# Merged scratch rows, row loads and masks on one queue, inverse roots on GpSimd, and unread matmuls in three places

### Which function is being tuned?

```python
x = x + attention(layernorm(x))         # 16 heads, 4 key/value heads, RoPE, ALiBi, tanh cap, causal
z = layernorm(x)
probs = softmax(z @ router_w.T);  top1_w, top1_idx = max(probs), argmax(probs)
w_q = clip(round(weight / 0.5), -1, 1) * scale[:, None]
for e in range(32):
    y = z @ (w_q * mask[e]).T
    out = where(top1_idx == e, y * top1_w, out)
x = x + out
```

### What was edited?

Four things are changed. (1) The two scratches become one whose row holds normed row, gate, numbers and x1 (1028 floats); batch 0's rows are put together in `early_rows` by two DMAs, batch 1's last `add_out` writes x1 into `late_rows`. (2) SyncE's queue issues both row loads and masks: masks into 14 free buffers, then six row tiles and two masks, then one row tile and one mask per expert. (3) The square root of the four LayerNorms moves from ScalarE (then a VectorE reciprocal) to a GpSimd power of -0.5, and the copy of the third logits moves behind two norms on ScalarE. (4) TensorE gets products that nobody reads: 48 transposes before the opening norm, 2 matmuls after each projection of the drain, 8 behind the last logits, 30 behind the last ranking. Some steps of GpSimd (the bias, a rope split) and the ranking of batch 0 are placed elsewhere, and `apply_mask(0)` moves behind the scatter.

```diff
-ROW = D + 4
+ACC, X1 = D + 4, D + 4
+ROW = X1 + D
...
             # sync
-            for t in range(NT):
-                sp.dma_start(x1_back[t][:, :], x1_token_rows[:, t]).then_inc(x1_back_in[t], 16)
+            sp.wait_ge(numbered, 1)
+            sp.wait_ge(route, ROUTED[1])
+            sp.dma_start(early_rows[:, :, 0:ACC], acc[:, 0:NT, :]).then_inc(acc_copied, 16)
+            sp.dma_start(early_rows[:, :, X1:ROW], x1_token_rows).then_inc(early_in, 16)
+            load_masks(len(free[0]))
+            sp.wait_ge(acc_copied, 16)
+            load_masks(len(free[1]))
+            sp.wait_ge(bank_read, EMPTIED[JOB[(HEADS, "out", NT - 1)]])
             sp.dma_start(scale_t[:, :], scale).then_inc(scale_in, 16)
...
+            load_masks(len(free[2]))
+            sp.wait_ge(rows_sent[0], 16 * NT)
+            load_masks(len(free[3]))
+            sp.wait_ge(bank_filled, JOB[LOGITS_JOB[3]] + 1)
+            load_masks(len(free[4]))
+            def load_rows(e):
+                i = e % ROW_BUFS
+                if e >= ROW_BUFS:
+                    sp.wait_ge(y_added, e - ROW_BUFS + 1)
+                    sp.wait_ge(idx_set, e - ROW_BUFS + 1)
+                sp.dma_start(row_in[i][:, :], rows_d[e * P:(e + 1) * P]).then_inc(row_landed[i], 16)
+            sp.wait_ge(rows_sent[1], 16 * NT)
+            for e in range(ROW_BUFS):
+                load_rows(e)
+            load_masks(2)
+            for e in range(E):
+                if e + ROW_BUFS < E:
+                    load_rows(e + ROW_BUFS)
+                if loaded[0] < E:
+                    load_masks(1)
...
             # tensor
                     elif kind == "out":
                         project_out(i, h - 1, n)
+                        if h == HEADS:
+                            spin(2)
...
                         turn_logits(i, n)
+                        if n == 3:
+                            spin(8)
                     elif kind == "rk":
                         rank(i, n)
+                        if n == 2:
+                            spin(30)
...
+            for _ in range(48):
+                nc.tensor.transpose(score_ps[:, 1, 0:P], ident[:, :], ident[:, :])
+            def spin(n):
+                for _ in range(n):
+                    mm(score_ps[:, 1, 512:1024].rearrange("p (a n) -> p a n", a=4), ones_bf[:, :],
+                       ones_bf[:, :].rearrange("p (a n) -> p a n", a=1).to_broadcast([P, 4, P]), start=True, stop=True)
...
             # scalar
-            root(3, STEPS_3[1] - 5, slice(4, NT))
-            keep_logits(2)
             act.wait_ge(ln_step, STEPS_3[1])
             for a in (4, 6):
-                norm(late_rows[:, a, 0:D], acc[:, NT + a, 0:D], 3, a, l2_normed)
+                norm(late_rows[:, a, 0:D], late_rows[:, a, X1:ROW], 3, a, l2_normed)
+            keep_logits(2)
...
-            act.wait_ge(rows_sent, 16 * TILES)
-            for e in range(ROW_BUFS):
-                load_rows(e)
...
-                if 2 <= e < E - ROW_BUFS + 2:
-                    load_rows(e - 2 + ROW_BUFS)
-                    load_x1(e - 2 + ROW_BUFS)
...
             # vector
-                ln(v.reciprocal(y0, root_a))
-                ln(v.tensor_tensor(z, y0, y0, ALU.mult))
+                ln(v.tensor_tensor(z, root_a, root_a, ALU.mult))
...
             # gpsimd
+            def root(i, step, tiles=slice(0, NT)):
+                pool.wait_ge(ln_step, step)
+                p.tensor_tensor(rs[i][:, 1, tiles], rs[i][:, 0, tiles], minus_half[:, :].to_broadcast(
+                    [P, tiles.stop - tiles.start]), ALU.pow).then_inc(ln_root, 1)
...
+            for t in range(6):
+                send_row(t)
+            root(3, STEPS_3[0] - 4, slice(0, 4))
+            for t in range(6, NT):
                 send_row(t)
             pool.wait_ge(bank_filled, JOB[(HEADS, "sum", 0)] + 1)
-            p.tensor_copy(late_rows[:, :, TOKEN:ROW], tokens[:, NT:TILES, :]).then_inc(numbered, 1)
-            for t in range(NT):
-                pool.wait_ge(x1_back_in[t], 16)
-                send_x1(t, x1_back[t][:, :])
+            p.tensor_copy(late_rows[:, :, TOKEN:X1], tokens[:, NT:TILES, :]).then_inc(numbered, 1)
+            root(3, STEPS_3[1] - 4, slice(4, NT))
...
-            for t in range(NT, TILES):
-                send_x1(t, acc[:, t, 0:D])
```

More of the change, by code:

```diff
@@ L1 @@
 from contextlib import ExitStack
+import itertools
 import numpy as np
@@ L84 @@
     (L2_HEAD + 1, 6): [("r2", 6)], (L2_HEAD + 2, 0): [("r2", 7)], (L2_HEAD + 2, 1): [("lg", 1)],
-    (L2_HEAD + 2, 2): [("lt", 1)], (L2_HEAD + 2, 4): [("pick", 0)], (L2_HEAD + 2, 6): [("rk", 0), ("slots", 0)],
+    (L2_HEAD + 2, 2): [("lt", 1)], (L2_HEAD + 2, 4): [("pick", 0)], (L2_HEAD + 3, 2): [("rk", 0), ("slots", 0)],
 }
@@ L156, in w_hooks @@
     if h < HEADS - 1 and (h + 1) % (2 * REP) == 0:
-        found[2] = w_of("v", (h + 1) // REP)
+        found[3 if h == LN_HEAD + 1 else 2] = w_of("v", (h + 1) // REP)
         found[4] = w_of("v", (h + 1) // REP + 1)
@@ L169, in w_done @@
     return JOB[(batch * H + n // 2 * 2 * REP, "v", NT // 2 - 1)] + 1
-MASK_BUFS, EARLY_MASKS, ROW_BUFS, Y_BANKS, Y_BUFS = 16, 5, 6, 4, 4
+ROW_BUFS, Y_BANKS, Y_BUFS = 6, 4, 4
 def block_kernel(nc, x, w, wo, bo, cosines, sines, negslopes, reach_near, reach_far, ident_in, token_in, past_in,
-                 expert_ids_in, earlier_in, empty_rows, router, weight, scale, masks, rows_d, x1_d, x1_token_d, out):
+                 expert_ids_in, earlier_in, empty_rows, router, weight, scale, masks, rows_d, x1_token_d, out):
     ctx = ExitStack()
@@ L197, in sem @@
             return ctx.enter_context(nc.semaphore(name))
-        acc = sb("acc", [P, TILES, ROW])
+        acc = sb("acc", [P, TILES, ACC])
         ident = sb("ident", [P, P])
         ones = sb("ones", [P, 1])
+        minus_half = sb("minus_half", [P, 1])
         tokens = sb("tokens", [P, TILES, 2])
@@ L275, in block_kernel @@
         wv_lo = at(probs_end + 4096, "wv_lo", [P, 2, DC, DH], F32R)
[L277 to L284, removed]
+        early_at = e0 + 3 * 8192
+        early_rows = at(early_at, "early_rows", [P, NT, ROW])
         weight_t = at(e1, "weight_t", [P, DC * D])
@@ L288, in block_kernel @@
         place[0] = e2
+        late_rows = sb("late_rows", [P, NT, ROW])
         late_logits_t = sb("late_logits_t", [E, 512])
-        late_rows_at = place[0]
-        late_rows = sb("late_rows", [P, NT, ROW])
+        scale_t = sb("scale_t", [P, D])
         row_in = [sb(f"row_in{i}", [P, ROW]) for i in range(ROW_BUFS)]
-        x1_in = [sb(f"x1_in{i}", [P, D]) for i in range(ROW_BUFS)]
         row_t = sb("row_t", [P, 2, D])
@@ L297, in block_kernel @@
         odd = sb("odd", [P, 1])
[L298 to L307, removed]
+        after = place[0]
+        second = base + NT * ACC * 4
+        free = [[e0 + 8192 * i for i in range(3)], [base, base + 8192], [after, after + 8192, second, second + 8192],
+                [early_at + 8192 * i for i in range(4)], [e1 + 8192], [e2 + 8192 * i for i in range(4)]]
+        assert after + 2 * 8192 <= end
+        mask = []
+        for offset in itertools.chain(*free):
+            mask.append(at(offset, f"mask{len(mask)}", [P, DC * D]))
         n_masks = len(mask)
@@ L320, in block_kernel @@
         wv_landed, wv_split_hi, wv_split_lo = sem("wv_landed"), sem("wv_split_hi"), sem("wv_split_lo")
-        scale_in = sem("scale_in")
+        scale_in, halves_set = sem("scale_in"), sem("halves_set")
         ln_normed_dve, l2_normed_dve = sem("ln_normed_dve"), sem("l2_normed_dve")
@@ L338, in block_kernel @@
         route, route_exp = sem("route"), sem("route_exp")
-        x1_back_in = [sem(f"x1_back_in{i}") for i in range(NT)]
-        rows_sent = sem("rows_sent")
-        x1_sent = [sem(f"x1_sent{i}") for i in range(B)]
+        acc_copied, early_in = sem("acc_copied"), sem("early_in")
+        rows_sent = [sem(f"rows_sent{i}") for i in range(B)]
         weight_in, weight_step = sem("weight_in"), sem("weight_step")
@@ L344, in block_kernel @@
         row_landed = [sem(f"row_landed{i}") for i in range(ROW_BUFS)]
-        x1_landed = [sem(f"x1_landed{i}") for i in range(ROW_BUFS)]
         weighted, idx_set = sem("weighted"), sem("idx_set")
@@ L417, in _ @@
                     load_wo(h)
-                for u in (1, -1, 2, 4):
+                for u in (1, -1, 2, 3, 4):
                     if u in hooks and hooks[u] + 1 < NW:
@@ L425, in _ @@
                     sp.dma_start(rows_d[some], empty_rows).then_inc(rows_cleared, 16)
-                    sp.dma_start(x1_d[some], empty_rows[:, 0:D]).then_inc(rows_cleared, 16)
                 if h == H + 1:
@@ L439, in _ @@
             sp.wait_ge(x1_stored, 16)
-            for t in range(NT):
-                sp.dma_start(x1_back[t][:, :], x1_token_rows[:, t]).then_inc(x1_back_in[t], 16)
-            sp.dma_start(scale_t[:, :], scale).then_inc(scale_in, 16)
[L443 to L459, removed]
+            sp.wait_ge(numbered, 1)
```

(116 more changed lines are left out.)

16 lines of the change are left out of this document (1 added, 15 removed).

### Where does the old version spend its time?

How to read it: one execution, slowest core, us unless ns; L and a number is a source line. 1 busy time by engine, 2 the same in 40 slices (tenths; PEclk the granted TensorE clock), 3 DMA queues, 4 the chain that set the end, 5 groups by cost and what they waited for, 6 DMA issues and landing times. The chain is left out here.

```text
span 1268.2 us, 15984 instructions
## 1 busy us (share of the span) xinstructions
PE 1133.2 (89%) x5519; PEld 899.1 (71%) x5519; DVE 935.7 (74%) x1267; ACT 660.7 (52%) x878; POOL 857.8 (68%) x832
## 2 busy tenths in 40 slices
PE   5969999999999998889999999999999887295996
PEld 4758888878888886687888887887787664142443
DVE  6657888875888887648888887688786776554672
ACT  3446666654665677445656666467676463110110
POOL 1498787884788785579788888386775456643453
PEclk9979999999999999889999998999899997689998
DMA  5022323214222200010200001000000058699851
GB/s 183 18 83 84 117 99 119 84 28 164 83 85 92 84 26 17 17 27 16 96 26 17 17 26 26 26 18 17 26 17 10 9 218 314 257 377 416 315 168 43
DMA packets 44143, 122.53 MB, mean 97 GB/s; under 512 B 6295, under 2 KB 6679, under 8 KB 39456
## 3 DMA queue, kind: packets, MB, share of 16 engines
q1 hardware_dynamic: 30448, 93.55, 21.1%
q10 hardware_dynamic: 8496, 15.34, 3.5%
q0 software_dynamic: 5120, 12.63, 2.6%
HBM read 106.77 MB, written 44.17 MB: 119 GB/s over the span
## 5 line engine op out<-in xcount | busy, mean ns | idle before, releaser
L1353 POOL TENSOR_TENSOR psums<-psums,probs 128x512 f32<-128x512 f32 (+3 forms) x256 | 263.1, 1028 | 82.4 <-ACT probs L737 67.1
L734 ACT ACTIVATE probs<-probs 128x1024 f32<-128x1024 f32 (+1 forms) x160 | 155.9, 974 | 180.2 <-DVE probs L997 179.0
L1043 DVE SCALAR_TENSOR_TENSOR acc<-work,rinv,acc 128x512 f32<-128x512 f32 x256 | 185.7, 745 | 38.3 <-PE work L482 37.7
L1003 DVE TENSOR_TENSOR p_lo<-probs,p_hi 128x1024 fp32r<-128x1024 f32 (+1 forms) x160 | 191.2, 1195 | 23.9 <-ACT p_hi L747 23.4
L747 ACT ACTIVATE p_hi<-probs 128x1024 fp32r<-128x1024 f32 (+1 forms) x160 | 155.1, 969 | 76.3 <-POOL probs L1343 56.4
L737 ACT ACTIVATE probs<-probs 128x1024 f32<-128x1024 f32 (+1 forms) x160 | 156.2, 976 | 5.1
L480 PE MATMUL score_ps<-q_hi,k_hi 128*128 128x512 f32 (+3 forms) x384 | 134.7, 351 | 11.2 <-POOL k_lo L1331 10.7
L480 PE MATMUL work<-wo_hi,ctx_hi 128*128 128x512 f32 x256 | 112.5, 440 | 30.9 <-DVE acc L1043 12.0
L480 PE MATMUL work<-xt_hi,w_hi 128*128 128x512 f32 x320 | 130.6, 408 | 10.1 <-DVE rope_b L975 4.6
L480 PE MATMUL ctx_ps<-p_hi,v_hi 128*128 128x512 f32 (+3 forms) x384 | 132.4, 345 | 5.2 <-DVE p_lo L1003 5.0
L481 PE MATMUL ctx_ps<-p_lo,v_hi 128*128 128x512 f32 (+3 forms) x384 | 135.1, 352 | 0.0
(11 more groups left out here) (153 smaller groups left out, 2471.5 us busy)
## 6 DMA issues: line engine op xcount, KB each, us to landing
mask<-masks_dram SPq DMA_DIRECT2D x32, 1024.0 KB, 12.5
rows_scratch<-empty_rows_dram SPq DMA_DIRECT2D x12, 1032.0 KB, 6.0
x_scratch<-empty_rows_dram SPq DMA_DIRECT2D x12, 1024.0 KB, 8.1
w_in<-w_dram SPq DMA_DIRECT2D x45, 256.0 KB, 2.7
row_in<-rows_scratch ACTq DMA_DIRECT2D x32, 258.0 KB, 9.1
wo_in<-wo_dram SPq DMA_DIRECT2D x32, 256.0 KB, 2.7
x_in<-x_scratch ACTq DMA_DIRECT2D x26, 256.0 KB, 10.0
acc<-x_dram SPq DMA_DIRECT2D x8, 256.0 KB, 5.7
```

What stands on the lines that cost most here:

```text
L734: f(probs[:, s, 0:w_], probs[:, s, 0:w_], ACT.Tanh, scale=1.0 / (TANH_CAP * DH ** 0.5)).then_inc(tanhed, 1)
L1003: v.tensor_tensor(p_lo[:, s, 0:w_], probs[:, c % P_SLOTS, 0:w_], p_hi[:, s, 0:w_].bitcast(F32), ALU.subtract).then_inc(p_split_lo, 1)
L1043: v.scalar_tensor_tensor(out=tile, in0=work[:, i % 2, :], scalar=rinv[:, t:t + 1], in1=tile, op0=ALU.mult, op1=ALU.add).then_inc(bank_read, 1)
L1353: p.tensor_tensor(sums, sums, a, ALU.add).then_inc(p_added, 1)
```

### What were the times without the change?

| what | us |
|---|---|
| median of 3 runs (1266.19 to 1268.8) | 1266.36 |
| the profiled execution, its own time | 1270.05 |
| its span in the trace | 1268.2 |
| busy: TensorE / VectorE / GpSimd / ScalarE | 1133.2 / 935.7 / 857.8 / 660.7 |
| first expert's turn starts / last product ends | 1111.06 / 1256.89 |
| first turn of the opening: 16 transposes from 11.04 | 3.41 |
| the same turn later: 16 transposes from 24.05 | 1.91 |

### Did it help?

The edit saved 3.2% of the run time.

The changed kernel takes 1225.64 us (median of 4 runs, 1224.09 to 1226.79) against 1266.28 (1265.32 to 1268.8): a ratio of 0.9675, 95% interval 0.9657 to 0.9694, 40.6 us less.

A forecast was written before the change was run, and what follows sets the result against it. It took the experts as bound by TensorE at 3.87 us each, with DMA slower for about 16. Experts -21, first row load -7, drain -4, opening about -1 sum to -33; less 3 for new waits: 1236 us, range 1227 to 1251.

The forecast's parts named there:

- the heads between stay as they are: Attention heads between the opening and the drain: claimed unchanged, so no gain was counted there.
- about 1 by warm transposes: Opening, ahead of the heads: warm transposes were claimed to gain about 1 us.
- The drain, -4: Behind the last head: unread matmuls -2, no ScalarE table load, earlier norms, about 1 given back; 4 us less in all.
- first row load: Row load ahead of the experts: 10.8 us among masks and x1 scatters should become about 4, so -7.
- The experts, -21: The 32 experts at the end: claimed to take about 125 us instead of 145.9, so -21.
- the backlog: Middle experts: DMA needs 4.4 us against 3.87 for about 16 experts; six row tiles of lead (23 us) cover it.
- 14 masks are there beforehand: Reason for the experts' -21: 14 masks are loaded before the experts begin; no size of its own.
- one queue for rows and masks: Reason for the experts' -21: row loads stand ahead of masks, each later mask follows a row tile; no own size.

### Why was the prediction wrong?

The forecast was 1236 us, 1227 to 1251; the kernel takes 1225.6. The direction was right. What failed first is the step "the heads between stay as they are", a term put at nothing: by the traces 21.5 of 46.3 us were gained between the first head's end and the last's, and 3.0 in the opening. What failed next is the drain: 4 us were to be won there, but counted to the landing of its last scatter 4.5 were lost. That the total missed by only 10 us is in part luck: behind the last head 32 us were forecast and 21.7 came, and the heads more than made up for it.

The largest cause of the measured gain that a run isolates lies in the heads: two moves in the order of work, the rope splits ahead of the last unit's sums on GpSimd, and one weight split a unit later. With these two put back alone the kernel took 1238.6 us, 12.9 more, and TensorE's waits for the rope split `k_lo`, 10.7 us before the change and 0.3 after it, were 10.6 us again.

- **The heads, taken as unchanged.** The forecast looked only at the four headline parts. The rope split is named in one sentence of the description, and the weight split only in the whole diff. In these traces GpSimd works in the order that the kernel gives it: what stands behind 3.8 us of sums starts that much later, and TensorE's next scores need it. The lead over the kernel before grows by 2.7 us up to the eighth reciprocal, 8.0 up to the sixteenth and 3.9 up to the 24th, where query and key ropes come late; with the two moves put back 1.2, 7.9 and 3.8 of these are gone. The power on GpSimd gave the heads another 4.6 us (a run with square roots on ScalarE), of which the whole kernel kept nothing that can be measured. The rest is only read from the traces: the bias in pieces instead of one block of 9.91 us at 75 us shortened TensorE's wait for `wo_lo` ahead of its first projection with `wo` from 9.92 to 4.00 us, the ranking of batch 0 moved by a head, and 4.0 us of lead come in the last head, 2.8 to 4.2 in every edited kernel too.

- **The opening, "about 1 by warm transposes".** This reason fell. The first 16 transposes did get faster, 2.23 us against 3.41, but TensorE was then idle for 3.6 us ahead of the projection, and without any unread matmuls the first reciprocal came at 89.2 us against 89.4. The second half's normed rows even began 5.2 us later (23.88 us against 18.66), 4.2 of it in four small steps: GpSimd began on the bias while VectorE worked on four columns per partition. VectorE's steps in the changed kernel (start, duration, engine, line, operation):

```profile
18.94 1.16 DVE L959 TENSOR_TENSOR rs<-rs 128x4 f32<-128x4 f32 x1 [1.20 <-POOL rs L1307]
20.14 1.21 DVE L960 SCALAR_TENSOR_TENSOR rs<-rs 128x4 f32<-128x4 f32 x1
21.38 1.22 DVE L961 SCALAR_TENSOR_TENSOR rs<-rs 128x4 f32<-128x4 f32 x1
22.63 1.21 DVE L962 SCALAR_TENSOR_TENSOR rs<-mean_var,rs 128x4 f32<-128x4 f32 x1
```

  beside GpSimd in the same kernel:

```profile
17.82 1.02 POOL L1307 TENSOR_TENSOR rs<-rs,minus_half 128x4 f32<-128x4 f32 x1 [3.39 <-DVE rs L949]
18.81 5.02 POOL L1392 TENSOR_TENSOR acc<-acc,bo_t 128x512 f32<-128x512 f32 x4
```

  and the same step in the kernel before, without that neighbour:

```profile
17.87 0.16 DVE L959 TENSOR_TENSOR rs<-rs 128x4 f32<-128x4 f32 x1
```

  Each step took about as long as one bias tile. The Trainium skill, "GPSIMD Engine Reference", section "Specifications", says that GpSimd shares its SBUF interfaces with VectorE and contends with its instructions of two SBUF inputs; 1.2 us against 0.16 agree. The loss came back, with 3.0 us more, by the first reciprocal; that the bias no longer blocks the end of the first head is read from the traces, and no run isolates it.

- **The drain, -4.** It shrank by 9.1 us to the last scatter's issue, but this step forgot what stands behind it. The DMA engines are busy from 1007 us on (a share of 0.97), and the scatter waits behind nine masks issued from 1038 us on: it lands after 16.3 us instead of 2.8. With five of these masks moved behind the first rows it landed after 4.4 us. So little of the drain's gain counts. Without unread matmuls the drain is 2.6 us longer and the kernel not slower (1222.0 us); with square roots on ScalarE it is 2.3 us longer and the kernel not slower either (1224.6). What the rest of the 9.1 us comes from is not shown.

- **The "first row load", -7.** The load meant is that of the second row tile, ahead of the first product; the stretch measured -6.4. With row loads back on ScalarE's queue this load took 10.15 us again instead of 4.42, so the one queue brings it; the kernel took 1228.6 us, 3.0 more, which is not clear of noise.

- **The experts, -21.** They measured -18.1, near in size, and TensorE waited only 1.4 us for rows, so the six row tiles of lead did cover the backlog. (An expert moved 1.7 MB, not 1.8, as the 32 output scatters moved 4.20 MB together.) But the two reasons given are not borne out. One was that 14 masks are there beforehand: the kernel before had also issued 14 ahead of its first turn on the chain. The other was one queue for rows and masks: with two queues again TensorE waited only 3.0 us for rows among the experts, against 17.7 before the change, though it also began 5.6 us later, with four more masks issued by then. Fewer bytes left to move explain a part: from that turn to the end 38.7 MB were moved instead of 41.3, some 6 us at 416 GB/s (an estimate). That is not all: with five masks moved behind the first rows 44.0 MB were left, more than before the change, and the experts took 138.8 us against 145.8. In the kernel before the first six x1 loads were issued only at 1117.97 us, and VectorE's first add waited for one until 1120.85. What one larger row in place of two loads is worth by itself was not tried, so the main cause of these 18.1 us stays open.

- **What sets the tail of the changed kernel.** With those five masks moved the experts took 11.1 us more and began 13.1 us sooner, and the time stayed (1224.9 us). With the first five masks held back until the drain, 8.5 us of DMA time went unused and the kernel took 1231.6 us, 6.0 more. So the DMA engines set when the tail ends: time that they stand idle from the first mask on is mostly lost, and the order of what they move matters little (0.7 us for the five masks, 3.0 for the second queue, both within the noise).

### What carries over to other kernels?

Go through a diff hunk by hunk for the order of work on an engine that works in the order given, as GpSimd does in these traces: two small moves were worth 12.9 us here, more than any other part that a run took back alone. Where the DMA engines are busy behind a stage, add up bytes from the first transfer on, and look at what the bytes are: of 5.2 MB more moved ahead of the experts most were copies that the change itself had added. An engine that finishes sooner then only waits longer for its transfers to land. The unread matmuls sped up the logits and won nothing here, as such a wait followed.

### What did the runs show of the hardware?

- A power of four columns on GpSimd took 1.02 to 1.08 us where ScalarE's square root took 0.20 and VectorE's reciprocal 0.18.
- Small VectorE steps with two inputs in SBUF stretched from 0.16 to 1.2 us while GpSimd worked on two-input tiles of 1.25 us.
- The last row scatter of GpSimd landed after 4.4, 16.3 or 24.2 us with four, nine or 14 masks issued ahead of it in the drain on another queue; in the kernel before, with rows half as long and a DMA share of 0.32 in the 7 us ahead of its issue, after 2.8 us.
- In the changed kernel TensorE's granted clock was 0.93 between 1060 and 1070 us, where the last 30 unread matmuls ended, and 0.50 between 1070 and 1080 us, where it was idle; 0.50 is the lower level, 1.2 GHz. The first product, from 1085.73 us on, took 5.18 us against 3.44 later.
